# Expert weights kept in place and addressed by a register, in a kernel of attention, mixture of experts and SSM

## The chip, the core and the metric

The kernel runs on one NeuronCore of a Trainium2 chip. A core has five engines with instruction streams of their own: TensorE (PE in the profile; its weight loads are listed as PEld), VectorE (DVE), ScalarE (ACT), GpSimd (POOL) and SyncE (SP), which only starts transfers here. They meet at semaphores. The metric is the device time in microseconds of one execution, lower is better.

## The reference

The input `x` has 4 sequences of 512 tokens, 2048 tokens in all, of 256 floats. Four layers are added to it in turn, each fed with a layer norm of `x`:

```python
x = x + attention(layernorm(x))        # 16 heads, latent keys and values, rotary part, causal
x = x + ffn(layernorm(x))              # the expert layer, below
x = x + ssm(layernorm(x))              # projection, conv, selective scan over 64 heads, gated norm, projection
x = x + ffn(layernorm(x))              # the same expert layer again

def ffn(x):                            # 8 experts, 2 per token
    g = softmax(x @ Wg + bg)                         # [tokens, 8]
    topv, topi = top_k(g, 2)
    h = gelu(x @ W1[e] + b1[e])                      # 256 -> 512, for expert e
    h = gelu(h @ W2[e] + b2[e])                      # 512 -> 512
    y = h @ W3[e] + b3[e]                            # 512 -> 256
    return sum over the two chosen e of topv[e] * y[e]
```

The reference computes all eight experts for each token and weighs six of them with zero; the kernel computes the two that count. All is in float32.

## The kernel before, in words

The stages run one after the other with a barrier between them. `ffn_stage` is called twice, as `ffn1` and `ffn2`; in the trace the first goes from 443 to 741 us and the second from 1254 us to the end. The change touches this function only.

**Products.** A float32 product is made of three float16 ones (`product3`, lines 112 to 117): each operand is split into a high and a low half, and high x high, high x low and low x high are summed in PSUM. A weight slab of one expert, high and low halves of W1, W2 and W3 side by side, is 2 MB, and eight of them (`W`, 128 KB in each of the 128 partitions) fit in SBUF.

**Prologue of a stage.** The layer norm is done in four groups of 512 tokens. For each group DVE makes the statistics (`statistics`, line 1263), DVE and ACT write the normalised rows `XN` (`normalise`), TensorE turns them (`turn`), ACT copies the high half and DVE the low half (`XTl`, line 1287), and TensorE makes the gate's logits. DVE calls `normalise` one group ahead of the group whose statistics it makes. SP stores `XN` to `xn_rows` in HBM in the meantime, as rows of 4 KB (`packed_rows`: four tokens lie side by side in one partition; `token_f` holds the token numbers that go with that order).

**Routing.** DVE picks two experts for each token, and counts and sorts the 4096 pairs of token and expert into units of 128 rows, each of one expert, at most 39 (`UNITS`). The list of the token in each row of each unit comes from 32 matmuls (line 1104) of one-hot matrices. DVE makes all 39-wide column matrices `at_col` in one instruction (line 1358), and then 32 row matrices `in_row` (line 1362), in which the token number stands instead of the one. DVE turns the result into integers `from_rows`, and Pool gathers the rows with indirect DMAs (`gather`, line 1033). `tile_expert` holds the expert of each tile.

**Tiles.** The units are worked off in 24 tiles: 15 wide ones of 256 rows and then 9 narrow ones of 128. All engines run through them unrolled, in this order on TensorE (`body(j)`): layer 2 of tile j, layer 1 of tile j+1, the turn of tile j+2's gathered rows (line 1116), layer 3 of tile j. Layers 1 and 2 use the weights as the stationary operand and stream 256 or 128 columns; layer 3 has the rows stationary and streams 256 columns of W3. A wide tile has 24 + 48 + 24 matmuls, a narrow one 24 + 48 + 12. ACT applies bias and gelu (line 1221), DVE splits the result into `hh` and `hl` (lines 1398, 1400) and adds the last bias (`finish`, line 1409, the last DVE step of a tile), and Pool scatters the rows of y to HBM (line 1040).

**Weights.** For each tile SP looks the expert up (`expert_of`, line 969: a load from `tile_expert` and two short register instructions), waits until the slab of tile j-8 is free, and loads the slab `j % 8` from HBM; tile 0's is loaded in two pieces (lines 1000, 1001), the others in one (line 1003). TensorE finds tile j's weights at a place known when the program is built. ACT and DVE look up the expert on their own, for their biases.

**Epilogue.** SP loads the rows of y back in eight pieces of half a megabyte (also `packed_rows`), and DVE adds them to `X`, weighed by the gate (line 1435); for two of the eight the last addition is Pool's.

## Time and profile before

| | |
|---|---|
| median of three runs | 1557.24 us |
| lowest and highest | 1556.91 and 1564.24 us |
| the profiled execution | 1557.24 us, span in the trace 1555.5 us |
| mean granted clock of TensorE | 0.897 of full speed |
| TensorE busy | 1230.6 us (79%), 13688 matmuls |
| DVE, Pool, ACT busy | 1003.2, 621.2, 617.3 us |
| moved by DMA | 209.89 MB |

The span is the time from the first to the last instruction of the profiled execution. "Busy" is the sum over an engine's instructions; an average over the whole span hides that the stages have different limits. In the page's forty slices TensorE stands at 9 tenths or more in slices 14 to 18 and 35 to 39, which are the tiles of the two expert stages, and the granted clock is at 9 tenths or more there too. Elsewhere the load is spread over DVE, Pool and ACT.

In the rows below a name such as `ffn_xs<-xn_rows,ffn_from_rows` says what an instruction writes and what it reads; in brackets stand the idle time ahead of it on its engine and what ended that time. "PEldq" and "SPq" are register instructions and DMA issues on the sequencer of TensorE and SP.

### The profile page before, as it was taken

To read this page: it belongs to the slowest core of one execution; us is meant where nothing else is said; L and a number is where in the kernel's file an instruction comes from. 1 tells how busy PE (TensorE), PEld (TensorE's weight loads), DVE (VectorE), ACT (ScalarE), POOL (GpSimd) and SP (SyncE) were. 2 spreads that over 40 slices of the span, in tenths; PEclk is the share of its full clock that TensorE was granted. 3 is DMA by queue.
4 is the path that set the end of the run, shared out by engine and by line. 5 is a ranking of instruction groups with operands and counts; after the bars stand their busy time and mean duration, and the time that the engine had idled before them with its cause. 6 is when DMAs were issued, how large, how long until landed. Compare 5 with 4: busy or idle time off the path is not lost. (4 is left out here: it accounts for less than half of the span.)

```text
span 1555.5 us, 35259 instructions
## 1 busy us (share of the span) xinstructions
PE 1230.6 (79%) x13688; PEld 936.0 (60%) x13688; DVE 1003.2 (64%) x2108; ACT 617.3 (40%) x1380; POOL 621.2 (40%) x540
## 2 busy tenths in 40 slices
PE   1789898989844999994456869888888846999992
PEld 1356665656533989883223436666666634898882
DVE  5478898888865555465586555766666465554565
ACT  4357676666641333342455631121111132333341
POOL 0245445454502333232304345775757502333322
PEclk8799999999965999997578968999999966999997
DMA  4656656666425976643100000000000036967634
GB/s 147 146 136 160 182 166 159 175 162 168 126 60 221 421 289 234 249 163 122 54 1 14 1 14 2 2 3 2 3 2 2 2 83 271 421 247 257 220 142 172
DMA packets 93701, 209.89 MB, mean 135 GB/s; under 512 B 33058, under 2 KB 64547, under 8 KB 87395
## 3 DMA queue, kind: packets, MB, share of 16 engines
q1 hardware_dynamic: 83938, 185.11, 36.4%
q0 software_dynamic: 7488, 20.46, 3.8%
q8 instruction: 109, 1.79, 0.5%
q10 hardware_dynamic: 2112, 2.10, 0.4%
q14 instruction: 54, 0.43, 0.1%
HBM read 152.84 MB, written 37.49 MB: 122 GB/s over the span
## 5 line engine op out<-in xcount | busy, mean ns | idle before, releaser
L1221 ACT ACTIVATE ffn_h<-ffn_bank,ffn_b 128x256 f32<-128x256 f32 (+1 forms) x384 | 144.7, 431 | 271.7 <-PE ffn_bank L117 268.6
L2190 POOL TENSOR_TENSOR ssm_GL<-ssm_L,ssml_G 128x512 f32<-128x512 f32 x128 | 164.9, 1298 | 109.5 <-DVE ssm_L L2099 109.5
L1398 DVE CAST ffn_hh<-ffn_h 128x512 f16<-128x512 f32 (+1 forms) x192 | 73.1, 381 | 185.9 <-ACT ffn_h L1221 185.1
L1033 POOL DMA_INDIRECT ffn_xs<-xn_rows,ffn_from_rows x78 | 78.5, 1007 | 271.2 <-PE ffn_bank L1116 184.7
L115 PE MATMUL ffn_bank<-ffn_hh,ffn_W 128*128 128x256 f16 (+1 forms) x768 | 180.2, 253 | 5.2 <-DVE ffn_hl L1400 5.0
L116 PE MATMUL ffn_bank<-ffn_hl,ffn_W 128*128 128x256 f16 (+1 forms) x768 | 180.0, 252 | 0.0
L117 PE MATMUL ffn_bank<-ffn_hh,ffn_W 128*128 128x256 f16 (+1 forms) x768 | 180.0, 252 | 0.0
L1955 PE MATMUL ssm_Y<-ssm_GL,ssmh_windows 64*32 64x64 f32 x4096 | 145.9, 224 | 8.6 <-POOL ssm_GL L2190 8.2
L2099 DVE TENSOR_TENSOR_SCAN ssm_L<-ssm_bank,ssmh_ident 128x512 f32<-128x512 f32 x128 | 151.2, 1209 | 1.7 <-PE ssm_bank L1938 1.6
L1955 PEld LDWEIGHTS ssm_Y<-ssm_GL,ssmh_windows 64*32 64x32 f32 x4096 | 125.0, 111 | 37.4 <-issue 25.8
L641 ACT ACTIVATE att_prob<-att_bank,att_nmax 128x512 f32<-128x512 f32 (+3 forms) x256 | 127.4, 526 | 29.8 <-DVE att_nmax L723 28.5
L730 DVE TENSOR_TENSOR att_ptl<-att_bank,att_pth 128x384 f16<-128x384 f32 (+1 forms) x192 | 114.0, 594 | 33.9 <-ACT att_pth L648 33.8
L2029 ACT ACTIVATE ssmh_windows<-ssml_dtx 128x64 f32<-128x64 f32 x128 | 32.7, 256 | 259.3 <-PE ssm_Y L1955 255.6
L648 ACT ACTIVATE att_pth<-att_bank 128x384 f16<-128x384 f32 (+1 forms) x192 | 101.5, 529 | 76.7 <-PE att_bank L588 76.7
L588 PE MATMUL att_bank<-main_identf,att_prob 128*128 128x128 f32 x640 | 99.2, 280 | 34.4 <-ACT att_prob L641 19.7
L1040 POOL DMA_INDIRECT y_rows<-ffn_y,ffn_to_rows x78 | 77.1, 988 | 122.3 <-DVE ffn_y L1409 87.0
L723 DVE TENSOR_REDUCE att_nmax<-att_bank 128x1 f32<-128x512 f32 (+3 forms) x256 | 117.6, 479 | 10.6 <-PE att_bank L578 10.3
L833 POOL TENSOR_TENSOR att_rope<-att_turned 128x512 f32<-128x512 f32 x36 | 45.7, 1269 | 193.4 <-DVE att_turned L768 134.9
L1400 DVE TENSOR_TENSOR ffn_hl<-ffn_h,ffn_hh 128x512 f16<-128x512 f32 (+1 forms) x192 | 113.8, 593 | 6.6
L588 PEld LDWEIGHTS att_bank<-main_identf,att_prob 128*128 128x128 f32 x640 | 71.8, 143 | 55.4 <-ACT att_prob L641 41.3
L115 PE MATMUL ffn_bank<-ffn_xTh,ffn_W 128*128 128x256 f16 (+1 forms) x384 | 92.4, 257 | 3.4 <-DVE ffn_xTl L1391 3.4
L116 PE MATMUL ffn_bank<-ffn_xTl,ffn_W 128*128 128x256 f16 (+1 forms) x384 | 92.3, 257 | 0.0
(348 smaller groups left out, 3186.3 us busy)
## 6 DMA issues: line engine op xcount, KB each, us to landing
ffn_W<-split_w SPq DMA_DIRECT2D x46, 2048.0 KB, 10.4
att_piece<-in_ffn_w SPq DMA_DIRECT2D x32, 512.0 KB, 5.4
split_w<-att_halves SPq DMA_DIRECT2D x32, 512.0 KB, 4.4
att_Q<-att_pair SPq DMA_DIRECT2D x64, 128.0 KB, 2.4
ffn_back<-y_rows SPq DMA_DIRECT2D x16, 512.0 KB, 7.2
att_KB<-att_krl SPq DMA_DIRECT2D x8, 512.0 KB, 5.5
att_Q<-att_pair SPq DMA_DIRECT2D x64, 64.0 KB, 2.1
xn_rows<-ffn_XN SPq DMA_DIRECT2D x8, 512.0 KB, 2.6
```

The source lines that it names most:

```text
L115: pe.matmul(out, ah, bh, start=start, stop=False)
L116: pe.matmul(out, ah, bl, start=False, stop=False)
L117: return pe.matmul(out, al, bh, start=False, stop=stop)
L588: ins = pe.transpose(bk[:, j * P:(j + 1) * P], prob[:, g % 2, at + j * P:at + (j + 1) * P], identf[:, :])
L641: ins = act.activation(prob[:, g % 2, p_at[i]:p_at[i] + n], bank[bk][:, at:at + n], ACT.Exp, bias=nmax[:, g % 2, i:i + 1])
L723: ins = dve.tensor_reduce(nmax[:, g % 2, i:i + 1], bank[bk][:, at:at + (i + 1) * P], AX.X, ALU.max, negate=True)
L730: dve.tensor_tensor(ptl[:, g % 2, at:at + n], bank[5 + (3 * g + c) % 2][:, 0:n], pth[:, g % 2, at:at + n], ALU.subtract).then_inc(pT_low, 1)
L1221: ins_ = act.activation(h[layer][:, m, 0:n], bank[1 + 2 * layer + u][:, (m % 2) * n:(m % 2 + 1) * n], ACT.Gelu, bias=bias[:, ds(e + m, 1)])
L1400: dve.tensor_tensor(hl[layer][:, half, 0:n], h[layer][:, half, 0:n], hh[layer][:, half, 0:n], ALU.subtract).then_inc(h_low[layer], 1)
L1955: ins = pe.matmul(Y[out_rows, q // 2 * 2 + par, q % 2, i, :], windows[rows, p % WINDOWS, x, i, at:at + GROUP], GL[rows, p % RING, x, i, :] ...
L2099: dve.tensor_tensor_scan(flat(L[:, p % RING, :, :, :]), bank[p % 2][:, :], ident8[:, :], 0.0, ALU.mult, ALU.add).then_inc(scan_done, 1)
L2190: pool.tensor_tensor(GL[:, p % RING, :, :, :].rearrange("p x i n -> p x (i n)"), L[:, p % RING, :, :, :].rearrange("p x i n -> p x (i n)") ...
```

## The change

Five things change in `ffn_stage`.

1. The slab of expert e now has a fixed place e in `W`, which is loaded once per stage: expert 0 at the stage's start, 1 and 2 behind the biases, 3 to 7 when the rows of tile 1 are gathered. SP looks nothing up any more; after its last issue it waits for the eight loads in turn and raises `experts_in` after each. TensorE looks up the tile's expert (`expert_of`), waits for `experts_in` above that expert, and addresses the weights with the register `w`, a byte offset in `W`, which is declared as bytes for it.
2. `tiles` runs the first twelve tiles in a loop of six turns with two tiles each, and the last twelve unrolled.
3. The one-hot columns `at_col` are made in 32 pieces, with the token number in them; Pool makes 24 (`POOL_HOT`), DVE 8. The `in_row` matrices hold plain ones.
4. `xn_rows` is stored and y is loaded back in rows of 1 KB (`group_rows`), and `token_f` numbers the tokens that way.
5. DVE calls `normalise(g)` in the turn of group g.

```diff
-        W = t.at("W", [P, NE * 2 * WCOLS], F16, w_at)
+        W = t.at("W", [P, NE * 4 * WCOLS], U8, w_at)
...
         def tiles(eng, body):
-            for j in range(NTILE):
+            with eng.Fori(0, NB) as m:
+                for par in range(2):
+                    body(m * 2 + par, par, 2)
+            for j in range(2 * NB, NTILE):
                 body(j, j % 2, min(2, NTILE - 1 - j))
 
         def expert_of(eng, j):
-            return eng.value_load(tile_expert[0:1, j:j + 1], min_val=0, max_val=NE - 1)
-
-        def tile_weights(j):
-
-            return W[:, j % NE * 2 * WCOLS:(j % NE + 1) * 2 * WCOLS]
+            at = tile_expert[0:1, j:j + 1] if isinstance(j, int) else tile_expert[0:1, ds(j, 1)]
+            return eng.value_load(at, min_val=0, max_val=NE - 1)
...
+            def expert(e):
+                sp.dma_start(W[:, e * 4 * WCOLS:(e + 1) * 4 * WCOLS].bitcast(F16), split_w[e, :, :]).then_inc(weights[e], 16)
+
+            expert(0)
             for g in range(G):
                 sp.wait_ge(norm_dve, g + 1)
                 sp.wait_ge(norm_act, g + 1)
-                sp.dma_start(packed_rows(xn_rows[1:, :], g), XN[:, g * TB:(g + 1) * TB, :]).then_inc(xn_stored, 16)
+                sp.dma_start(group_rows(xn_rows[1:, :], g), XN[:, g * TB:(g + 1) * TB, :]).then_inc(xn_stored, 16)
...
-            sp.wait_ge(tiles_ready, 1)
-            for j in range(NTILE):
-                src = split_w[ds(expert_of(sp, j), 1), :, :].rearrange("e p n -> p (e n)")
-                if j >= NE:
-
-                    sp.wait_ge(y_psum, j - NE + 1)
-                if j == 0:
...
-                else:
-                    sp.dma_start(tile_weights(j), src).then_inc(weights[j % NE], 16)
+            expert(1)
+            expert(2)
+            sp.wait_ge(xs_loaded[1], 32)
+            for e in range(3, NE):
+                expert(e)
+            for e in range(NE):
+                sp.wait_ge(weights[e], 16)
+                sp.sem_inc(experts_in, 1)
...
             pool.wait_ge(made, 11)
+            pool.wait_ge(col_ready, 1)
+            for i in range(POOL_HOT):
+                pool.tensor_scalar(at_col[:, i, :], cols16[:, :], col_f[:, i:i + 1], token_f[:, i % NT:i % NT + 1], ALU.is_equal,
+                                   ALU.mult).then_inc(pool_hot, 1)
+
...
             for i in range(PAIR):
+                if i < POOL_HOT:
+                    pe.wait_ge(pool_hot, i + 1)
                 pe.wait_ge(hot_ready, i + 1)
...
-            def high_low(j, at, n):
-                w = tile_weights(j)
-                return w[:, at:at + n], w[:, at + WCOLS:at + WCOLS + n]
+            def high_low(w, at, n):
+
+                return (W[:, ds(w + 2 * at, 2 * n)].bitcast(F16), W[:, ds(w + 2 * (at + WCOLS), 2 * n)].bitcast(F16))
...
             def layer1(j):
-                n = width(j)
-                if j:
-                    loaded_weights(j)
-                else:
-                    pe.wait_ge(first_in, 16)
+                e, n = expert(j), width(j)
+                pe.wait_ge(experts_in, e + 1)
                 pe.wait_ge(xT_low, j + 1)
+                w = e * (4 * WCOLS)
...
-            normalise(0)
             for g in range(G):
+                normalise(g)
                 if g + 2 < G:
                     statistics(g + 2)
...
-                if g + 1 < G:
-                    normalise(g + 1)
...
-            dve.tensor_tensor(at_col[:, :, :], cols16[:, :].unsqueeze(1).broadcast_to([P, PAIR, C]),
-                              col_f[:, :].unsqueeze(2).broadcast_to([P, PAIR, C]), ALU.is_equal)
...
             for i in range(PAIR):
-                dve.tensor_scalar(in_row[:, i, :], rows16[:, :], row_f[:, i:i + 1], token_f[:, i % NT:i % NT + 1], ALU.is_equal,
-                                  ALU.mult).then_inc(hot_ready, 1)
+                if i >= POOL_HOT:
+                    dve.tensor_scalar(at_col[:, i, :], cols16[:, :], col_f[:, i:i + 1], token_f[:, i % NT:i % NT + 1],
+                                      ALU.is_equal, ALU.mult)
+                dve.tensor_scalar(in_row[:, i, :], rows16[:, :], row_f[:, i:i + 1], None, ALU.is_equal).then_inc(hot_ready, 1)
```

The instructions of three engines show where they moved. First TensorE, in the narrow tiles of `ffn1`: the last groups of a layer 2 and the start of the next tile's layer 1. Before:

```order
L115 MATMUL ffn_bank<-ffn_hh_8400,ffn_W 128x128
L116 MATMUL ffn_bank<-ffn_hl_8402,ffn_W 128x128
L117 MATMUL ffn_bank<-ffn_hh_8400,ffn_W 128x128
L115 MATMUL ffn_bank<-ffn_xTh,ffn_W 128x128 [waits ffn1_xT_low,ffn1_weights0]
L116 MATMUL ffn_bank<-ffn_xTl,ffn_W 128x128
L117 MATMUL ffn_bank<-ffn_xTh,ffn_W 128x128
```

And the same place after the change (lines 116 to 118 are `product3` now; `L978` is the lookup, and `L1145` the base that is worked out from it):

```order
L116 REGISTER_ALU
L116 MATMUL ffn_bank<-ffn_hh_8400,ffn_W 128x128
L117 MATMUL ffn_bank<-ffn_hl_8402,ffn_W 128x128
L118 REGISTER_ALU
L118 MATMUL ffn_bank<-ffn_hh_8400,ffn_W 128x128
L978 TENSOR_LOAD ffn_tile_expert
L978 ISA x2
L1145 REGISTER_ALU
L116 ISA [waits ffn1_xT_low,ffn1_experts_in]
L116 MATMUL ffn_bank<-ffn_xTh,ffn_W 128x128
L117 MATMUL ffn_bank<-ffn_xTl,ffn_W 128x128
L118 REGISTER_ALU
```

Each group of three products has two register instructions now, one ahead of its first and one ahead of its third product, and between two layers stands the lookup, with the wait on a register instruction instead of the matmul.

SP, from the stores of the normalised rows on, before (the last four rows come once for each further tile):

```order
L986 DMA xn_rows<-ffn_XN 128x1024 [waits ffn1_norm_act,ffn1_norm_dve] x4
L988 DMA ffn_b<-in_L_ffn_b 128x32x1 x2
L990 DMA ffn_b3b<-in_L_ffn_b 128x2048
L969 TENSOR_LOAD ffn_tile_expert [waits ffn1_tiles_ready]
L969 ISA x2
L1000 ISA
L1000 DMA ffn_W<-split_w 128x2x1024
L1001 ISA
L1001 DMA ffn_W<-split_w 128x2x3072
L969 TENSOR_LOAD ffn_tile_expert
L969 ISA x2
L1003 ISA
```

And after:

```order
L988 DMA ffn_W<-split_w 128x8192
L994 DMA xn_rows<-ffn_XN 128x4x256 [waits ffn1_norm_act,ffn1_norm_dve] x4
L996 DMA ffn_b<-in_L_ffn_b 128x32x1 x2
L998 DMA ffn_b3b<-in_L_ffn_b 128x2048
L988 DMA ffn_W<-split_w 128x8192 x2
L988 DMA ffn_W<-split_w 128x8192 [waits ffn1_xs_loaded1]
L988 DMA ffn_W<-split_w 128x8192 x4
L1011 DMA ffn_back<-y_rows 128x4x256 [waits ffn1_weights0,ffn1_weights1,ffn1_weights2,ffn1_weights3,ffn1_weights4,ffn1_weights5,ffn1_weights6,ffn1_weights7,ffn1_y_stored1,ffn1_y_stored0]
```

The lookups and the 24 loads behind them are gone from SP; three loads stand ahead of the routing and five behind the first gathers, and the waits that raise `experts_in` stand between the last of them and the loads of y.

DVE, at the one-hot matrices. Before:

```order
L1357 CAST ffn_col_f<-ffn_slot_i 128x32 [waits ffn1_ordered]
L1358 TENSOR_TENSOR ffn_at_col<-ffn_cols,ffn_col_f 128x1248 [waits ffn1_ordered]
L1360 SCALAR_TENSOR_TENSOR ffn_row_f<-ffn_col_f,ffn_slot_f 128x32
L1362 TENSOR_SCALAR ffn_in_row<-ffn_rows,ffn_row_f,ffn_token_f 128x128 [waits ffn1_ordered]
L1362 TENSOR_SCALAR ffn_in_row<-ffn_rows,ffn_row_f,ffn_token_f 128x128 x31
```

After, the pair of the last two rows comes eight times:

```order
L1368 CAST ffn_col_f<-ffn_slot_i 128x32 [waits ffn1_ordered]
L1370 SCALAR_TENSOR_TENSOR ffn_row_f<-ffn_col_f,ffn_slot_f 128x32 [waits ffn1_col_ready]
L1375 TENSOR_SCALAR ffn_in_row<-ffn_rows,ffn_row_f 128x128 [waits ffn1_ordered]
L1375 TENSOR_SCALAR ffn_in_row<-ffn_rows,ffn_row_f 128x128 x23
L1373 TENSOR_SCALAR ffn_at_col<-ffn_cols,ffn_col_f,ffn_token_f 128x39
L1375 TENSOR_SCALAR ffn_in_row<-ffn_rows,ffn_row_f 128x128
```

The large instruction is gone from DVE, and the other 24 pieces stand on Pool, ahead of its first gather.

## Rows read from the trace of the kernel before

**Rows 1.** Line 1409, two stretches: instruction, count, ns min/median/max, first to last start us

```profile
L1409 DVE TENSOR_TENSOR ffn_y<-ffn_bank,ffn_b3b x14: 690/690/692, 512.8 to 654.5; 128x512 f32<-128x512 f32 x14
...
L1409 DVE TENSOR_TENSOR ffn_y<-ffn_bank,ffn_b3b x10: 423/425/691, 664.8 to 718.2; 128x256 f32<-128x256 f32 x9, 128x512 f32<-128x512 f32 x1
```

**Rows 2.** A wide and a narrow tile: length, PE, PEld, DVE, ACT, POOL, clock, DMA, GB/s

```profile
512.80:523.70 10.90, 10.90 (x102) 9.81 (x101) 5.77 (x10) 3.85 (x9) 4.29 (x5) 1.00 1.00 417
670.69:676.69 6.00, 5.92 (x91) 5.29 (x88) 3.63 (x10) 2.71 (x9) 1.63 (x2) 1.00 0.99 403
```

**Rows 3.** Weight loads, narrow tile, in time: start, length, what, idle and releaser

```profile
684.87 0.10 PEld L115 LDWEIGHTS ffn_bank<-ffn_xTh,ffn_W 128*128 128x128 f16 x1
...
686.21 0.20 PEld L1116 LDWEIGHTS ffn_bank<-main_identf,ffn_xs 128*128 128x128 f32 x2
686.77 0.10 PEld L115 LDWEIGHTS ffn_bank<-ffn_W,ffn_hh 128*128 128x128 f16 x1 [0.35 <-DVE ffn_hl L1400]
...
688.53 0.10 PEld L115 LDWEIGHTS ffn_bank<-ffn_hh,ffn_W 128*128 128x128 f16 x1 [0.56 <-DVE ffn_hl L1400]
```

**Rows 4.** Waits of TensorE, 440 to 780 us: total us, times, longest

```profile
PE ffn_bank L1116 <- DMA ffn_xs<-xn_rows,ffn_from_rows: 9.2, 1, 9.2
```

**Rows 5.** TensorE's register instructions, SSM projection; columns as in rows 1

```profile
L115 PEldq FUSED_REGOPS  x2: 46/46/46, 881.5 to 881.8; - x2
...
L116 PEldq ALU_OP  x2: 32/34/36, 881.6 to 881.9; - x2
...
L1565 PEldq ALU_OP  x2: 32/32/32, 882.0 to 882.1; - x2
...
L1574 PEldq FUSED_REGOPS  x1: 42/42/42, 882.2 to 882.2; - x1
...
L1597 PEldq FUSED_REGOPS  x4: 46/46/46, 892.5 to 892.9; - x4
```

**Rows 6.** SP: expert lookup and whole weight loads; columns as in rows 1

```profile
L969 SPq TENSOR_LOAD <-ffn_tile_expert x1: 288/288/288, 485.6 to 485.6; - x1
...
L1003 SPq DMA_DIRECT2D ffn_W<-split_w x46: 337/338/849, 486.3 to 1480.7; - x46
```

**Rows 7.** One-hot columns to first product, in time; last, line 1033's landing

```profile
472.64 1.46 DVE L1358 TENSOR_TENSOR ffn_at_col<-ffn_cols,ffn_col_f 128x1248 f16<-128x1248 f16 x1
...
474.24 7.23 DVE L1362 TENSOR_SCALAR ffn_in_row<-ffn_rows,ffn_row_f,ffn_token_f 128x128 f16<-128x128 f16 x32
...
484.52 0.95 POOL L1033 DMA_INDIRECT ffn_xs<-xn_rows,ffn_from_rows  x1 [0.30 <-issue]
...
487.02 0.95 POOL L1033 DMA_INDIRECT ffn_xs<-xn_rows,ffn_from_rows  x1 [0.30 <-issue]
...
491.46 1.09 PE L1116 MATMUL ffn_bank<-main_identf,ffn_xs 128*128 128x128 f32 x4 [9.18 <-DMA ffn_xs<-xn_rows,ffn_from_rows]
...
494.23 0.37 PE L115 MATMUL ffn_bank<-ffn_xTh,ffn_W 128*128 128x256 f16 x1 [1.69 <-DVE ffn_xTl L1391]
...
DMA to landing us min/median/max: 3.1/7.2/7.9
```

**Rows 8.** `XTl` in ln2's stage, then the first expert stage; as rows 1

```profile
L204 DVE TENSOR_TENSOR ssmi_XTl<-ln_bank,ssmi_XTh x8: 678/685/692, 753.5 to 764.3; 128x512 f16<-128x512 f32 x8
...
L1287 DVE TENSOR_TENSOR ffn_XTl<-ffn_bank,ffn_XTh x8: 680/691/692, 453.6 to 460.7; 128x512 f16<-128x512 f32 x8
```

**Rows 9.** A small Pool instruction: count, busy us, mean ns, idle before

```profile
L1022 POOL IOTA ffn_cols<- 128x39 f16 x2 | 0.3, 165 | 0.0
```

**Rows 10.** DVE with and without Pool's additions; columns as in rows 2

```profile
728.00:732.00 4.00, 0.00 (x0) 0.00 (x0) 3.90 (x3) 1.71 (x4) 3.44 (x2) 0.50 1.02 411
...
736.00:740.00 4.00, 0.00 (x0) 0.00 (x0) 3.90 (x11) 0.00 (x0) 0.00 (x0) 0.50 0.00 0
```

**Rows 11.** Transfers: count, KB each, us from issue to landing

```profile
out<-main_X ACTq DMA_DIRECT2D x4, 512.0 KB, 3.0
...
xn_rows<-ffn_XN SPq DMA_DIRECT2D x8, 512.0 KB, 2.6
```

More of the change, by code:

```diff
@@ L11 @@
 I32 = mybir.dt.int32
+U8 = mybir.dt.uint8
 ALU = mybir.AluOpType
@@ L931, in ffn_stage @@
         loaded, biases = sem("loaded"), sem("biases")
-        weights, first_in = [sem(f"weights{i}") for i in range(NE)], sem("first_in")
+        weights = [sem(f"weights{e}") for e in range(NE)]
+        experts_in = sem("experts_in")
         ordered, made, cleared = sem("ordered"), sem("made"), sem("cleared")
@@ L949, in ffn_stage @@
         block = t.block()
-        units = lambda j: 1 if j >= WIDE else 2
+        NB = (WIDE - 2) // 2
+        units = lambda j: 1 if isinstance(j, int) and j >= WIDE else 2
         width = lambda j: units(j) * P
@@ L1022, in _ @@
             pool.iota(cols16[:, :], [[1, C]], base=0, **exact).then_inc(made, 1)
[L1023 removed]
+            pool.iota(token_f[:, :], [[P, NT]], base=1, channel_multiplier=1, allow_small_or_imprecise_dtypes=True).then_inc(made, 1)
             pool.wait_ge(cleared, 3)
@@ L1154, in layer3 @@
             def layer3(j):
+                w = expert(j) * (4 * WCOLS)
                 pe.wait_ge(h_low[1], 2 * j + 2)
```

34 lines of the change are left out of this document (17 added, 17 removed).

## The prediction, made before the changed kernel had run

> **What bounds the kernel now.** I read the waits of TensorE over the stretch of the first expert stage first, then the busy table of single stretches, then single lines. A stage (from 443 to 741 us, and again from 1254 us to the end) is a serial prologue of some 50 us, 24 tiles, and an epilogue of some 20 us. The tile tail is the place to look at: line 1409 runs once at each tile's end, and its starts give the pace. Fourteen wide tiles take (654.5 - 512.8)/13 = 10.90 us each, nine narrow ones (718.2 - 664.8)/9 = 5.93 us each [rows 1]. In the wide ones TensorE has no gap: 96 products and 4 transposes fill the 10.90 us, 0.109 us a product. In a narrow one it is busy 5.92 of 6.00 us, also at full clock [rows 2]. A narrow tile is a loop of two parts. Layer 1's 24 products take 686.21 - 684.87 = 1.34 us, 0.167 for three, so the 48 of layer 2 take 2.67, and from the end of layer 1 to the start of the next layer 2 pass 688.53 - 686.21 = 2.3 us, in which weight loads wait 0.35 and 0.56 us for DVE's `hl` [rows 3]. In the prologue TensorE waits 9.2 us for the first gathered rows [rows 4].
>
> **The register steps.** This decides the case. After the change W stands still and the address comes from a register, so between TensorE's products stand register instructions: per group of three, one ahead of the first product and one ahead of the third. No product of the old stages has such a step, but the loop of the SSM projection has. There the sequencer's steps start at 881.5, 881.6, 881.8, 881.9, 882.0, 882.1 and 882.2 us, one to six products between them; the ALU_OP itself is 32 ns. Six steps in 0.7 us: 0.117. Four others take 892.5 to 892.9: 0.13 [rows 5]. The three plain ones after 881.9 are 0.10 to 0.11 apart. I take 0.115 us a step, whatever lies between.
> - Wide tiles: two steps are 0.23 us against 3 x 0.109 = 0.33 us of products. Hidden, cost 0. The cover is that 0.10 us per group: 24 groups of layers 1 and 2 give 2.4 us a tile, against three table lookups of 0.6 us (below), each with a wait behind it that was met at least 0.7 us ahead (the 10.90 us has no gap). If it were gone, each 0.01 us a group costs 24 x 15 x 2 x 0.01 = 7 us.
> - Narrow tiles: 0.23 against 0.167. Layer 2 has 32 steps: 3.68 - 2.67 = 1.01 us. Layer 1 has 16: 1.84 - 1.34 = 0.50 us. Layer 3 streams 256 columns and stays hidden.
> - The lookup of the tile's expert now stands on TensorE too, between layer 2 and the next layer 1. On SP the same lookup begins at 485.6, and two short register instructions (some 0.1 us together) and the load at 486.3 follow [rows 6]: 0.6 us. With two more register steps (the semaphore's value, the base) it is 0.83 us. Where the sequencer is the bound no backlog hides it, so all of it counts.
> - The waits for `h_low0` and `xT_low` now stand on register instructions. What was queued ready behind a waiting product is queued only afterwards: 2 x 0.115 = 0.23 us.
> Together 2.57 us a narrow tile, x 9 x 2 stages = **+46.3**. Nearest ends: 0.10 and 0.13 a step, lookup fully hidden or 0.9: 1.3 to 3.4 a tile, +23 to +61.
>
> The Trainium skill ("Advanced Engine Details and Errata", Engine Queue Depths) gives TensorE a queue of 64. No row here shows it full in a narrow tile. By it 32 pairs of load and product would be 1.8 us of backlog and would cover the lookup; 0.83 x 18 = 15 us would go and the time be some 1593. The backlog must first form, and 0.23 against 0.167 doesn't form one, so I don't go by it.
>
> **The other parts**, per stage:
> - Weights: eight loads instead of 24, issued by SP without a lookup. The first product waits for `xTl` [rows 7] and later ones for `hl` [rows 3], none for a load of W, so the traffic saved is worth nothing by itself. The first tile changes. Its gather's second half, issued 484.52, is in use at 491.46 because 4 MB of weights move at once (the four gathers land after 3.1 to 7.9 us). With experts 0 to 2 in before, 3.1 us does: 487.6, and the first product, 2.77 us later in the trace, at 490.4. But it now waits for `experts_in`, which SP raises only after tile 1's gather (487.02 + 3.1 = 490.1) and five issues at 0.34 us and a gap, 0.4 each (up to 0.85) [rows 6, 7]: 492.1 against 494.23. **-2.1**, ends -3.8 and +0.2.
> - `normalise` is no longer a group ahead. ln2's stage of this kernel has that very order: its eight `XTl` go from 753.5 to 764.3 (10.8 us), those here from 453.6 to 460.7 (7.1) [rows 8]. Of the 3.7 us one cast of 1.3 (weights alongside) is not of the order: **+2.4**, ends 1.1 and 3.7. It is on the path, the routing starts from the last logits.
> - One-hot columns: DVE loses the op of 1.46 us [rows 7] and gets eight small ones, 0.16 each by the nearest shape [rows 9]: -0.2. Pool makes 24 beside DVE's 24 rows. 24 x 0.165 = 4.0 us is less than DVE's 24 x 0.226 (32 in 7.23) = 5.4, so alone it hides. But while Pool adds at the end, DVE starts 3 ops in 4 us, and 11 once Pool is through [rows 10]. If each Pool op holds DVE, 24 x 0.165 = 4.0 us. I take half: **+1.8**, ends -0.2 and +3.8. What is late behind it: `from_rows`, Pool's own gather, the tiles.
> - The skill names the same port ("Advanced Engine Details and Errata", GPSIMD Details): Pool shares a read and a write interface with DVE, in conflict only in a 2-port mode or with two SBUF inputs. The additions of rows 10 have two, the one-hot op has one tensor input. Whether it runs 2-port no row shows; if not, the term is -0.2 and the time 4 us lower.
> - Rows of 1 KB instead of 4 KB: half a megabyte lands in 3.0 us (the output's) against 2.6 [rows 11]. The stores hide, Pool waits later for `from_rows`. At the end the first loads start DVE's row of 14 us: **+0.5**, ends 0 and 1.9 (0.4 x 8, less what DVE's queue hides).
> - Loops: six turns of two tiles. The steps of rows 5 lie right behind such a turn of the SSM loop, and its products ran on: 0. For code that must be fetched anew I leave 2.5 us.
>
> Per stage -2.1 + 2.4 + 1.8 + 0.5 = +2.6, twice +5.2. Sum 46.3 + 5.2 = 51.5. The profiled execution took 1557.24 us, 1.7 around its span of 1555.5, and is the median of the three. 1557.2 + 51.5 = 1608.7; I say **1608**.
>
> **Rivals.**
> - Register steps overlap with the array (the queue absorbs them). For: in the SSM loop no product is late by one; those products last 0.216 us, so this is weak. Then only the +5.2 remain: 1562, no change by the bound (0.5%, 8 us, is what a measurement here can tell).
> - Faster: steps hidden, and the first tile at its best. Place: the gather at 484.52. It decides if SP's five issues aren't in its way and Pool doesn't hold DVE: -3.8 - 0.2 + 1.1 = -2.9 a stage, and per tile the 0.35 + 0.56 us of waits shorten without the weights' traffic by up to 0.3 x 9. -5.6 x 2: 1546. Against: the `hl` waits are chains of ACT and DVE, no DMA in them.
> - A dynamic product costs a step more, 0.2 us (881.6 to 881.8 is one such). A group is 0.4 us: wide +0.07 x 24 x 15 = 26 us, narrow (0.23 x 24 + 1.06) x 9 = 59 a stage: 1557 + 170 + 5 = 1732.
> - The clock falls to its lower level (1.2 GHz) in the narrow tiles, since the array stands still a third of the time. In rows 2 it is at the upper one (1.00). Layer 2 48 x 0.111 = 5.3, layer 1 2.7, layer 3 and transposes 3.0, lookup 0.8: 11.8 against 5.93, +5.9 x 18 = 106, + 5: 1668.
> - Change that doesn't do what it says: the narrow tiles' products keep static addresses. The order of instructions excludes it (register rows stand between them).
>
> **How the numbers follow.** Forecast 0.70 (own range 1585 to 1632, from the ends above), hidden steps 0.08, faster 0.05, dearer product 0.06, clock 0.11. Leaving out the dearest, the two low ones, and thin ends: 1572 to 1668. Slower 0.70 + 0.06 + 0.11 = 0.87, same 0.08, faster 0.05.
>
> **What would show it.** Narrow tiles at 8.5 us by the y line's starts, wide ones still at 10.9; register rows on TensorE 0.11 to 0.12 apart; three narrow weight loads every 0.23 us; a gap of about 0.9 us ahead of layer 1; the clock at 1.00 there. First product 2 us earlier after `from_rows`; last `XTl` 2.4 us later; DVE's 24 rows slower than 5.4 us or not. I am wrong in the main if narrow tiles stay under 7 us, or wide ones leave 10.9.

## The result, and the profile after

The changed kernel takes 1610.28 us (median of four runs, 1610.17 to 1614.36), the kernel before 1558.91 us over its four: a ratio of 1.0331, interval 1.0299 to 1.0363. It is 3.3% slower. The forecast was 1608, range 1572 to 1668.

The profiled execution took 1614.81 us, 57.6 more than that of before. 4.4 us of these lie ahead of `ffn1`, in code that is the same in both: in the thirteen traces of this study that stage starts anywhere from 442.1 to 448.2 us. The two stages hold nearly all of the rest, 26.4 and 26.3 us, which is 52.7 and agrees with the 51.4 between the medians.

The page of the kernel after:

```profile
span 1613.1 us, 38540 instructions
...
PE 1262.7 (78%) x13688; PEld 954.0 (59%) x13689; DVE 1002.6 (62%) x2123; ACT 617.8 (38%) x1381; POOL 645.1 (40%) x588
...
PEclk9899999999857999998577958999999858999997
...
ffn_W<-split_w SPq DMA_DIRECT2D x16, 2048.0 KB, 11.0
```

The weights are moved sixteen times now (eight a stage) instead of 48, the total falls from 209.89 to 142.58 MB, and no tile is quicker for it. TensorE's clock in the slices of the tiles is where it was. The tile ends (line 1421 now), as in [rows 1]:

```profile
L1421 DVE TENSOR_TENSOR ffn_y<-ffn_bank,ffn_b3b x14: 691/692/693, 522.8 to 664.3; 128x512 f32<-128x512 f32 x14
...
L1421 DVE TENSOR_TENSOR ffn_y<-ffn_bank,ffn_b3b x10: 424/425/692, 675.0 to 747.9; 128x256 f32<-128x256 f32 x9, 128x512 f32<-128x512 f32 x1
```

Fourteen wide tiles take (664.3 - 522.8)/13 = 10.88 us each, as before. The nine narrow ones take (747.9 - 675.0)/9 = 8.1 us instead of 5.93, and that is 19.5 us a stage. Single stretches, as in [rows 2] (length, then busy us and count of PE, PEld, DVE, ACT, POOL, then clock, DMA share, GB/s), of a wide tile and of the seven narrow tiles in the middle:

```profile
580.00:590.92 10.92, 10.92 (x103) 9.83 (x101) 5.87 (x10) 3.84 (x10) 3.97 (x5) 1.00 0.16 48
682.30:740.90 58.60, 52.03 (x603) 43.56 (x602) 25.11 (x69) 19.12 (x62) 10.75 (x11) 1.00 0.09 28
```

The seven take 58.6 us, 8.37 each, at full clock. In the wide tile TensorE is busy throughout. Now one narrow tile from close by, its weight loads in time as in [rows 3], at the start of layer 2, at its end, at the start of the next layer 1, and at the starts of the turn, of layer 3 and of the next layer 2:

```profile
715.37 0.10 PEld L116 LDWEIGHTS ffn_bank<-ffn_hh,ffn_W 128*128 x1 [0.39 <-issue]
...
715.60 0.10 PEld L116 LDWEIGHTS ffn_bank<-ffn_hh,ffn_W 128*128 x1
...
715.82 0.10 PEld L116 LDWEIGHTS ffn_bank<-ffn_hh,ffn_W 128*128 x1
...
716.11 0.10 PEld L116 LDWEIGHTS ffn_bank<-ffn_hh,ffn_W 128*128 x1
...
719.12 0.10 PEld L118 LDWEIGHTS ffn_bank<-ffn_hh,ffn_W 128*128 x1
720.10 0.10 PEld L116 LDWEIGHTS ffn_bank<-ffn_xTh,ffn_W 128*128 x1 [0.89 <-issue]
...
721.85 0.20 PEld L1126 LDWEIGHTS ffn_bank<-main_identf,ffn_xs 128*128 128x128 f32 x2
722.03 0.10 PEld L116 LDWEIGHTS ffn_bank<-ffn_W,ffn_hh 128*128 128x128 f16 x1
...
723.71 0.10 PEld L116 LDWEIGHTS ffn_bank<-ffn_hh,ffn_W 128*128 x1 [0.39 <-issue]
```

Three loads take 0.225 us (715.37, 715.60, 715.82) where before they took 0.167, and the fourth group came 0.06 us late (716.11). Layer 2 lasts 3.8 us from 715.37 to behind 719.12, and 0.98 us pass between the starts of its last load (719.12) and of layer 1's first (720.10). "issue" in the brackets says that no semaphore ended a wait of the load itself; the waits stand on register instructions now. The `xTl` that layer 1 waits for had been written by 715.61 us, so it wasn't that either. The sequencer's rows for the same stretches (count, then ns shortest/middle/longest, then first to last start):

```profile
L116 PEldq ALU_OP  x4: 32/32/32, 716.1 to 716.7; - x4
...
L978 PEldq TENSOR_LOAD <-ffn_tile_expert x1: 299/299/299, 719.2 to 719.2; - x1
...
L978 PEldq SEQ_ASSERT  x1: 18/18/18, 719.7 to 719.7; - x1
```

Four of the steps ahead of a first product start from 716.1 to 716.7, 0.2 us from one to the next and with one of the other kind between them; by the loads' 0.225 it is 0.1125 a step, though an `ALU_OP` itself lasts 32 ns. The lookup begins at 719.2, and its last part at 719.7; the base, the wait and the first step follow.

The prologue of `ffn1`, in time (start, length):

```profile
479.63 0.19 DVE L1370 SCALAR_TENSOR_TENSOR ffn_row_f<-ffn_col_f,ffn_slot_f 128x32 f32<-128x32 f32 x1
479.79 12.51 POOL L1049 TENSOR_SCALAR ffn_at_col<-ffn_cols,ffn_col_f,ffn_token_f 128x39 f16<-128x39 f16 x24 [30.11 <-DVE ffn_col_f L1368]
479.86 4.09 DVE L1375 TENSOR_SCALAR ffn_in_row<-ffn_rows,ffn_row_f 128x128 f16<-128x128 f16 x24
...
492.94 0.20 DVE L1381 CAST ffn_from_rows<-ffn_bank 128x39 int32<-128x39 f32 x1 [5.43 <-PE ffn_bank L1114]
...
498.29 1.09 PE L1126 MATMUL ffn_bank<-main_identf,ffn_xs 128*128 128x128 f32 x4 [4.92 <-DMA ffn_xs<-xn_rows,ffn_from_rows]
...
501.25 2.60 SPq L988 DMA_DIRECT2D ffn_W<-split_w  x5
...
504.04 0.39 PE L116 MATMUL ffn_bank<-ffn_xTh,ffn_W 128*128 128x256 f16 x1 [4.67 <-SPq L1006]
```

The same steps stand in [rows 7]. To read both kernels alike I cut each stage at six events and compare (us, `ffn1` of the two profiled executions):

| stretch | before | after | difference | forecast |
|---|---|---|---|---|
| first statistics to last `XTl` | 17.4 | 19.9 | +2.5 | +2.4 |
| to the first row matrix | 13.5 | 12.2 | -1.3 | |
| to `from_rows` | 7.7 | 13.1 | +5.4 | (both) +1.8 |
| to the first turned row | 9.5 | 5.35 | -4.1 | |
| to the first product | 2.8 | 5.75 | +3.0 | (both) -2.1 |
| to the end of tile 0 | 18.6 | 18.8 | +0.2 | 0 |
| 14 wide intervals | 151.9 | 152.2 | +0.3 | 0 |
| 9 narrow intervals | 53.4 | 72.9 | +19.4 | +23.1 |
| to the last addition | 22.8 | 23.9 | +1.1 | +0.5 |
| stage | 297.7 | 324.1 | +26.4 | +25.7 |

In `ffn2` no stretch stands more than 0.6 us elsewhere.

### The profile page after: what moved, and what is told of

Same layout as the page of the kernel before. It is cut to its first block and busy times, and to the rows that moved or that the text cites. A ratio compares the mean times of both kernels' runs of the same rounds, so it can differ in the third digit from the quotient of the medians.

```text
span 1613.1 us, 38540 instructions
## 1 busy us (share of the span) xinstructions
PE 1262.7 (78%) x13688; PEld 954.0 (59%) x13689; DVE 1002.6 (62%) x2123; ACT 617.8 (38%) x1381; POOL 645.1 (40%) x588
## 2 busy tenths in 40 slices
DMA packets 97493, 142.58 MB, mean 88 GB/s; under 512 B 32513, under 2 KB 76290, under 8 KB 95042
## 5 line engine op out<-in xcount | busy, mean ns | idle before, releaser
L116 PE MATMUL ffn_bank<-ffn_hh,ffn_W 128*128 128x256 f16 (+1 forms) x768 | 191.7, 252 | 6.7 <-DVE ffn_hl L1412 4.5
L117 PE MATMUL ffn_bank<-ffn_hl,ffn_W 128*128 128x256 f16 (+1 forms) x768 | 191.9, 252 | 0.0
L118 PE MATMUL ffn_bank<-ffn_hh,ffn_W 128*128 128x256 f16 (+1 forms) x768 | 191.6, 252 | 0.0
L589 PE MATMUL att_bank<-main_identf,att_prob 128*128 128x128 f32 x640 | 99.5, 281 | 35.8 <-ACT att_prob L642 19.4
L116 PE MATMUL ffn_bank<-ffn_xTh,ffn_W 128*128 128x256 f16 (+1 forms) x384 | 97.9, 257 | 22.1 <-issue 12.6
L117 PE MATMUL ffn_bank<-ffn_xTl,ffn_W 128*128 128x256 f16 (+1 forms) x384 | 97.9, 257 | 0.0
```

Of the source, the lines that this page charges most:

```text
L116: pe.matmul(out, ah, bh, start=start, stop=False)
L117: pe.matmul(out, ah, bl, start=False, stop=False)
L118: return pe.matmul(out, al, bh, start=False, stop=stop)
L589: ins = pe.transpose(bk[:, j * P:(j + 1) * P], prob[:, g % 2, at + j * P:at + (j + 1) * P], identf[:, :])
```

## Experiments

Eleven kernels were run. Each keeps all of the changed kernel but what is named, except the last two, which start from the kernel before. The stretches of the table above are read from each trace; where one run stands without repeats, they count and not its time. The kernels of experiments 1 to 3 multiply with wrong weights, as their expectations say, and are for timing only.

### 1. No address from a register

```diff
-                e, n = expert(j), width(j)
-                pe.wait_ge(experts_in, e + 1)
+                n, at_slab = width(j), slab(j)
+                pe.wait_ge(experts_in, slab_in(j))
...
-                w = e * (4 * WCOLS)
+                w = at_slab * (4 * WCOLS)
```

`slab` gives a number known when the program is built, in layers 2 and 3 too, and `slab_in` is 1, 2 or 8.

Expected: 

> The changed kernel, but TensorE takes the weights of tile j from a slab whose place is known when the program is built (slab 0 or 1 by the tile's parity in the loop, j modulo 8 after it), and looks no expert up, so the tiles are multiplied with other experts' weights. All else of the change stays. Theory (register steps and lookup on TensorE's sequencer are the whole loss of the tiles): narrow tiles return from 8.4 to 5.9 us, a stage from first to last tile from 225 to 205 us, the time is 1610 - 2 x 19.7 = 1571 us. Rival (the tiles are slower since weights and rows meet in memory in another way, or since the loads come late): narrow tiles stay over 7 us, 1600 or more.

Measured: 1575.9 us (1574.69 and 1577.11), ratio to before 1.0107 (1.005 to 1.0164). The tile ends of `ffn1`:

```profile
L1434 DVE TENSOR_TENSOR ffn_y<-ffn_bank,ffn_b3b x10: 424/425/692, 673.0 to 726.0; 128x256 f32<-128x256 f32 x9, 128x512 f32<-128x512 f32 x1
```

Nine intervals in 53.0 us, 5.89 each, against 5.93 in the kernel before. In both kernels the fourteen wide intervals sum to 151.9 to 152.3 us. A stage takes 304.7 and 303.9 us instead of 324.1 and 324.0. So the residence of the weights, their place, and the loads at another time cost no tile anything; the loss in narrow tiles is all in what the sequencer does for the register. The two stages together are 39.5 us shorter, against 39.4 expected. Nor does a narrow tile gain more than 0.05 us from the missing traffic, where the prediction's faster rival had up to 0.3. The time is 5 us over the 1571 all the same, and 2.3 of these lie in the SSM layer between the stages, whose code is the same (515.5 us here, 513.2 in the changed kernel; in the thirteen traces it takes 512 to 517). No row places the rest.

### 2 and 3. One and three register steps in a group of three products

```diff
 # one step
-                return (W[:, ds(w + 2 * at, 2 * n)].bitcast(F16), W[:, ds(w + 2 * (at + WCOLS), 2 * n)].bitcast(F16))
+                high = W[:, ds(w + 2 * at, 2 * n)].bitcast(F16)
+                return high, high
 # three steps
+            def other(w, at):
+                return W[:, ds(w + 2 * at + P, 2 * P)].bitcast(F16)
...
+                pe.matmul(out, ah, bh, start=start, stop=False)
+                pe.matmul(out, al, bh, start=False, stop=False)
+                return pe.matmul(out, third, bl, start=False, stop=stop)
```

In the kernel with three steps `third` is what `other` returns, in layers 1 and 2; layer 3 stays as it is. The traces have 1, 2 and 3 register instructions to a group.

Expected, one step: 

> The changed kernel, but in layers 1, 2 and 3 the low half of the weights is replaced by the high half again, so that the address of the third product is that of the first and one register step stands in a group of three products instead of two; the small correction term is wrong. The lookup stays. Theory (a group takes the longer of its products and its steps of 0.1125 us): 0.1125 against 0.167 in narrow tiles, so three weight loads return to 0.167 us, layer 2 from 3.86 to 2.7 us, layer 1 from 1.83 to 1.35; and as the sequencer now runs ahead by 0.055 us a group, 0.9 us in layer 2, most of the lookup's 0.84 us is covered: narrow tiles of 5.9 to 6.8 us, I take 6.2; time 1610 - 18 x 2.2 = 1571. Rival (every product with an address from a register is dearer, whatever stands between them): narrow tiles stay at 8.4, time 1610.

Expected, three steps: 

> The changed kernel, but in layers 1 and 2 the third product of each group reads weights at an address of its own (half a block further on, so the correction term is wrong), which makes three register steps a group. Theory: a group takes 3 x 0.1125 = 0.34 us in narrow tiles: layer 2 5.4 us instead of 3.86, layer 1 2.7 instead of 1.83, a narrow tile 10.8 instead of 8.4. In wide tiles 0.34 is more than the products' 0.327, so nothing covers the three lookups of a tile in the loop: some 12 us instead of 10.9 there. Time 1610 + 18 x 2.4 + 24 x 1.1 = 1680. Rival (cost by product): no change, 1610.

Measured: 1577.9 and 1699.3 us. The tile ends of `ffn1`, first of the kernel with one step, narrow tiles:

```profile
L1422 DVE TENSOR_TENSOR ffn_y<-ffn_bank,ffn_b3b x10: 423/424/692, 674.9 to 729.0; 128x256 f32<-128x256 f32 x9, 128x512 f32<-128x512 f32 x1
```

then of the kernel with three, wide and narrow tiles:

```profile
L1430 DVE TENSOR_TENSOR ffn_y<-ffn_bank,ffn_b3b x14: 690/691/692, 520.7 to 677.6; 128x512 f32<-128x512 f32 x14
...
L1430 DVE TENSOR_TENSOR ffn_y<-ffn_bank,ffn_b3b x10: 424/424/692, 689.8 to 789.0; 128x256 f32<-128x256 f32 x9, 128x512 f32<-128x512 f32 x1
```

Narrow tiles take 54.1/9 = 6.0 us with one step, 8.1 with two, 99.2/9 = 11.0 with three. The rival, a product that is dear because its address comes from a register, would have left all three alike, since all have the same 24 + 48 such products. Wide tiles take 10.9, 10.9 and (677.6 - 520.7)/13 = 12.1 us: there a group of products lasts 0.327 us, so two steps are hidden and three are not. With one step the lookup is nearly hidden as well. This is the weight loads of that kernel at the end of a layer 2:

```profile
713.00 0.10 PEld L118 LDWEIGHTS ffn_bank<-ffn_hh,ffn_W 128*128 x1
...
713.16 0.10 PEld L118 LDWEIGHTS ffn_bank<-ffn_hh,ffn_W 128*128 x1
713.48 0.10 PEld L116 LDWEIGHTS ffn_bank<-ffn_xTh,ffn_W 128*128 x1 [0.22 <-issue]
```

Every third load starts 0.16 to 0.17 us behind the last (713.00, 713.16), and the gap for the lookup is 0.22 us instead of 0.89. A sequencer that needs 0.11 of each 0.167 us gets 0.05 ahead per group, 0.9 us over the 16 groups of a layer 2, and most of the lookup is covered by that. Expected were 6.2 us a tile. The two stages took 305.1 and 304.4 us, 38.5 less than in the changed kernel, 1 short of the forecast; the other 6 us by which this single run misses 1571 lie outside the stages, where the code is the same.

Three steps took 19 us more than expected (1699 against 1680). Some 13 of these are in wide tiles and the first tile (12.1 us where 12 was a guess, and the last two wide ones and tile 0 as well, which I had left out), some 7 in narrow ones (11.0 where 10.8 was said, and `ffn2` like it). Nearly all of the latter is the clock: most full tiles take the 10.7 to 10.9 us that were forecast, and two in each stage take 12.3 to 12.4. Two neighbouring narrow tiles of that kernel, columns as in rows 2:

```profile
711.40:722.30 10.90, 10.16 (x87) 8.29 (x85) 3.68 (x11) 2.77 (x9) 1.96 (x2) 0.84 0.08 25
722.30:734.70 12.40, 11.61 (x92) 9.07 (x91) 3.62 (x11) 2.77 (x9) 1.96 (x2) 0.86 0.11 27
```

The granted clock is 0.84 and 0.86 there, a mix of the two levels of 1.2 and 2.4 GHz, where a group of three products takes 0.34 us. In the tile of 10.90 us the lower level falls mostly on layer 1, whose pace is the register steps', and costs little; in the longer tile it falls on layer 3, whose twelve products take 2.35 us (731.64 to 733.99) instead of 1.2. With 0.225 in the changed kernel the clock was 1.00.

### 4. The lookup twice

```diff
+                expert_of(pe, j)
                 e, n = expert(j), width(j)
```

Expected: 

> The changed kernel, with the lookup of the expert made twice ahead of each layer 1. Theory (in narrow tiles no backlog hides it): each narrow tile is longer by the second lookup, 0.6 us, wide tiles stay at 10.9: time 1610 + 18 x 0.6 = 1621. Rival (TensorE's queue of waiting products covers a lookup, and the loss is in the steps alone): narrow tiles stay at 8.4, 1610.

Measured: 1630.1 us. The wide tiles stayed at 10.92. In `ffn1` nine narrow intervals took 78.4 us instead of 72.9, 0.6 a tile on the mean, and in `ffn2` 82.4. The tile ends of `ffn1`, then the first load of a layer 1 at full clock:

```profile
L1422 DVE TENSOR_TENSOR ffn_y<-ffn_bank,ffn_b3b x10: 424/425/693, 674.2 to 752.6; 128x256 f32<-128x256 f32 x9, 128x512 f32<-128x512 f32 x1
...
714.40 0.10 PEld L116 LDWEIGHTS ffn_bank<-ffn_xTh,ffn_W 128*128 x1 [1.57 <-issue]
```

The gap ahead of layer 1 is 1.57 us instead of 0.89, 0.68 more for one lookup where 0.6 was said. Both stages' middle tiles:

```profile
690.90:745.50 54.60, 45.46 (x515) 38.30 (x515) 21.47 (x59) 16.35 (x53) 8.79 (x9) 0.97 0.09 26
1535.10:1592.60 57.50, 48.79 (x516) 42.29 (x515) 21.49 (x59) 16.35 (x53) 8.79 (x9) 0.85 0.09 25
```

54.6 us for six tiles at a clock of 0.97, and 57.5 for six at 0.85: the second stage lost some 4 us more than the first, which goes with the lower clock. The stages are 15 us longer than in the changed kernel, against 11 expected; the rest of the 1630 lies outside them. The rival falls: with two register steps to a group no backlog covers a lookup in narrow tiles. The state of the prediction's clock rival, to which it gave a chance of 0.11, is near, though here only in part of the tiles. It is nearer still than one lookup: in the kernel of experiment 6, whose narrow tiles are those of the changed kernel, the last tile of `ffn1` took 7.89 us instead of 6.98, and that of `ffn2` 8.33:

```profile
731.55:739.44 7.89, 6.01 (x59) 4.54 (x57) 1.86 (x6) 1.25 (x4) 0.97 (x1) 0.86 0.06 19
1568.20:1576.53 8.33, 6.50 (x59) 4.78 (x57) 1.86 (x5) 1.25 (x4) 0.97 (x1) 0.82 0.05 18
```

### 5. `normalise` one group ahead

```diff
+            normalise(0)
             for g in range(G):
-                normalise(g)
...
+                if g + 1 < G:
+                    normalise(g + 1)
```

Expected: 

> The changed kernel with DVE's normalise called one group ahead again, as before. Theory (the order on DVE costs the prologue 2.4 to 2.6 us a stage): from the first statistics to the last XTl 17.4 us instead of 19.9, the time some 5 us lower, 1605. Rival (the 2.6 us come from the weight load and the 1 KB stores that run beside the layer norm): the stretch stays at 19.9 us and the time at 1610.

Measured: 1604.7 us, the stretch 17.38 us in both stages instead of 19.9. The eight `XTl`, as in [rows 8], of the changed kernel:

```profile
L1300 DVE TENSOR_TENSOR ffn_XTl<-ffn_bank,ffn_XTh x8: 680/691/692, 458.1 to 467.7; 128x512 f16<-128x512 f32 x8
```

and of this one:

```profile
L1300 DVE TENSOR_TENSOR ffn_XTl<-ffn_bank,ffn_XTh x8: 680/692/692, 453.0 to 460.1; 128x512 f16<-128x512 f32 x8
```

9.6 us from first to last against 7.1. The order alone costs 2.5 us a stage, the loads and stores beside it nothing.

### 6. Column matrices on DVE

```diff
-            for i in range(POOL_HOT):
-                pool.tensor_scalar(at_col[:, i, :], cols16[:, :], col_f[:, i:i + 1], token_f[:, i % NT:i % NT + 1], ALU.is_equal,
-                                   ALU.mult).then_inc(pool_hot, 1)
...
+            dve.tensor_tensor(at_col[:, :, :], cols16[:, :].unsqueeze(1).broadcast_to([P, PAIR, C]),
+                              col_f[:, :].unsqueeze(2).broadcast_to([P, PAIR, C]), ALU.is_equal)
```

Expected: 

> The changed kernel with the one-hot columns made by DVE in one instruction again and the token number in the row matrices, as before; Pool makes none. Theory (Pool's 24 pieces of 0.53 us are the chain, DVE isn't slowed by them): the stretch from the first row matrix to from_rows returns from 13.1 to 7.7 us, the stretch before it grows from 12.2 to 13.5, 4.0 us a stage less in sum, time 1602. Rival (the port that DVE and Pool share was the cost): then DVE's row matrices would have been slower beside Pool than alone, above 0.17 us each; alone, without the token product, they can't be read here, but with it they should be 0.226 as before in both theories, so it is the trace of the changed kernel that speaks (24 in 4.1 us), and this run only prices the whole: the same 8 us.

Measured: 1606.0 us; the two stretches took 13.55 and 7.73 us, as before the change, 4.0 us a stage less than with Pool. What the changed kernel's Pool instructions took, while DVE was at work and after it had ended its own:

```profile
L1049 POOL TENSOR_SCALAR ffn_at_col<-ffn_cols,ffn_col_f,ffn_token_f x14: 509/536/627, 479.8 to 486.6; 128x39 f16<-128x39 f16 x14
...
L1049 POOL TENSOR_SCALAR ffn_at_col<-ffn_cols,ffn_col_f,ffn_token_f x10: 506/506/798, 487.1 to 491.8; 128x39 f16<-128x39 f16 x10
```

0.536 us beside DVE and 0.506 alone, and DVE's first 24 row matrices took 4.09 us beside it, 0.17 each. So working side by side costs Pool 6%. This trace doesn't have DVE's row matrices without Pool; experiment 8 has one, and by it DVE loses at most 0.02 us on some of them. The Trainium skill ("Advanced Engine Details and Errata", GPSIMD Details) names conflicts with DVE instructions in a 2-port mode or with two SBUF inputs. The row matrices have one tensor input, and the small cost agrees with the rule if they don't run in a 2-port mode, which no row shows. Pool is simply slow at its own instruction: 24 x 0.53 = 12.7 us.

### 7. Rows of 4 KB

```diff
-                sp.dma_start(group_rows(xn_rows[1:, :], g), ...)
+                sp.dma_start(packed_rows(xn_rows[1:, :], g), ...)       # the loads of y and token_f too
```

Expected: 

> The changed kernel with xn_rows stored and y loaded in rows of 4 KB again. Theory (short rows cost the loads of y 0.5 to 1 us a stage and nothing ahead): from the last tile's end to the last addition 22.8 us instead of 23.3 to 23.9, all else as it is: 1608 to 1610. Rival (the rows of 1 KB also slow the layer norm or make the gathers quicker): the layer norm's stretch falls below 19.9, or the gather's rises above 5.4.

Measured: 1610.9 us. The epilogue took 22.96 and 22.88 us, against 23.9 and 23.3 in the changed kernel and 22.8 and 22.9 before; the layer norm and the gathers stayed at 19.9 and 5.3 to 5.5. 1 KB rows cost 0.4 to 1.0 us a stage, at the end only. All thirteen traces agree: from the last tile's end the epilogue takes 22.8 to 23.15 us with 4 KB rows and 23.15 to 24.0 with 1 KB.

### 8. Pool makes 16, and `experts_in` is raised early

```diff
-    POOL_HOT = 3 * PAIR // 4
+    POOL_HOT = PAIR // 2
...
             sp.wait_ge(xs_loaded[1], 32)
+            for e in range(3):
+                sp.wait_ge(weights[e], 16)
+                sp.sem_inc(experts_in, 1)
             for e in range(3, NE):
                 expert(e)
```

Expected: 

> The changed kernel with two edits that act in different stretches: Pool makes 16 of the 32 column matrices instead of 24 (DVE 16), and SP raises experts_in for experts 0 to 2, whose loads are long in, ahead of its five last issues and not behind them. Theory: 16 x 0.53 = 8.5 us on Pool, and DVE 5.5 + 16 x 0.19 = 8.5, so from the first row matrix to from_rows 8.8 us instead of 13.1; and the first product comes when xTl is there, 3.0 us behind the first turned rows instead of 5.75. A stage is 7 us shorter, time 1596. Rival for the first (a port shared by the two engines): no gain from the split, as DVE's pieces would be slowed by Pool's. Rival for the second (weights 1 or 2 or xTl are late anyway): the first product stays 5 us or more behind.

Measured: 1600.0 us, stages of 318.1 and 317.4 us, 6.0 and 6.6 shorter, where 7 was said. From the first row matrix to `from_rows` 9.40 us (expected 8.8): half the matrices on each engine are still 0.3 us behind what DVE alone does, 12.18 + 9.40 against 13.54 + 7.73. The first product followed the first turned row by 3.14 us instead of 5.75, and its wait for SP fell from 4.7 to 2.1 us. In time:

```profile
474.96 8.32 POOL L1052 TENSOR_SCALAR ffn_at_col<-ffn_cols,ffn_col_f,ffn_token_f 128x39 f16<-128x39 f16 x16 [30.09 <-DVE ffn_col_f L1371]
...
478.69 0.26 DVE L1378 TENSOR_SCALAR ffn_in_row<-ffn_rows,ffn_row_f 128x128 f16<-128x128 f16 x1
478.87 0.33 DVE L1376 TENSOR_SCALAR ffn_at_col<-ffn_cols,ffn_col_f,ffn_token_f 128x39 f16<-128x39 f16 x1
...
483.32 0.24 DVE L1378 TENSOR_SCALAR ffn_in_row<-ffn_rows,ffn_row_f 128x128 f16<-128x128 f16 x1
483.48 0.28 DVE L1376 TENSOR_SCALAR ffn_at_col<-ffn_cols,ffn_col_f,ffn_token_f 128x39 f16<-128x39 f16 x1
```

Pool is done at 483.28 us and DVE's last piece ends behind 483.9, so with 16 each DVE is the later of the two. The pieces that DVE starts after Pool's end also price the sharing: the one at 483.32 is followed by the next after 0.16 us, the one at the same place of an earlier turn, beside Pool, after 0.18 (478.69 to 478.87). Two row matrices in three are at 0.16 beside Pool too.

### 9. No loop

```diff
-            with eng.Fori(0, NB) as m:
-                for par in range(2):
-                    body(m * 2 + par, par, 2)
-            for j in range(2 * NB, NTILE):
+            for j in range(NTILE):
```

Expected: 

> The changed kernel with all 24 tiles unrolled, no loop on any engine. Theory (the turns of the loop are hidden behind TensorE's waiting products in wide tiles): the first twelve intervals between tile ends stay at 131.0 us in sum, the time at 1610. Rival (the loop's jumps cost, or spare the fetching of code): 131 us becomes 129 or less, or 133 or more, or the waits of narrow tiles change.

Measured: 1614.4 us in one run; the first twelve intervals sum to 130.99 us in both stages, against 130.8 and 131.4 with the loop, and the other stretches stand as in the changed kernel. The loop costs and brings nothing.

### 10 and 11. From the kernel before: later loads, and expert 0 ahead

```diff
 # 10
+                if j == 1:
+                    sp.wait_ge(xs_loaded[1], 32)
 # 11
+            sp.dma_start(tile_weights(0), split_w[0, :, :]).then_inc(weights[0], 16)     # at the stage's start
...
-            for j in range(NTILE):
+            sp.wait_ge(xs_loaded[1], 32)
+            for j in range(1, NTILE):
```

Expected, 10: 

> The kernel before with one wait: SP loads tile 0's weights as before and holds the load of tile 1 and all behind it until tile 1's rows are gathered. Theory (the gathers landed late since weights moved beside them): 2 MB beside them instead of 4 and more, so from from_rows to the first turned row 7 us instead of 9.4; tile 1's weights, issued some 7 us later, are needed 20 us after that, so no tile waits. Time 1557 - 2 x 2.4 = 1552.5. Rival (the gathers take what they take, or tile 0's own weights are the rival load): 9.4 us stays, time 1557.

Expected, 11: 

> The kernel before, with tile 0's weights taken to be those of expert 0 (as they are for these inputs) and loaded at the stage's start, and all other tiles' loads held until tile 1's rows are gathered. This takes the useful part of the change without addresses from registers. Theory: as in the changed kernel 5.3 us from from_rows to the first turned row instead of 9.4, and the first product 2.8 to 3.1 us behind it; nothing else moves, narrow tiles stay at 5.9: a stage 4 us shorter, time 1557.4 - 8 = 1549. Rival (the seven slabs loaded late hold up tiles 1 to 7, as each of 2 MB takes 5 us and more): tiles 1 to 7 are over 10.9 us and the gain is lost, 1557 or more.

Measured: with the hold alone 1561.2 us, ratio 1.0008 (0.999 to 1.0025), no change; with expert 0 ahead 1550.0 us, ratio 0.9945 (0.9927 to 0.9963): half a per cent less, clear of noise, though short of the 2% that would count as faster. The first turned row of `ffn1` in kernel 10:

```profile
495.75 1.09 PE L1118 MATMUL ffn_bank<-main_identf,ffn_xs 128*128 128x128 f32 x4 [8.62 <-DMA ffn_xs<-xn_rows,ffn_from_rows]
```

and in kernel 11, with the first product behind it:

```profile
486.20 1.09 PE L1113 MATMUL ffn_bank<-main_identf,ffn_xs 128*128 128x128 f32 x4 [5.11 <-DMA ffn_xs<-xn_rows,ffn_from_rows]
488.98 0.37 PE L115 MATMUL ffn_bank<-ffn_xTh,ffn_W 128*128 128x256 f16 x1 [1.69 <-DVE ffn_xTl L1385]
```

The wait for gathered rows was 9.2 us before [rows 4]; it is 8.6 and 5.1 here. It is tile 0's own 2 MB, already in flight, that the gathers are late beside, so holding what is behind it gains 0.6 us only, and my theory of experiment 10 put the blame on the wrong load. In kernel 11 nothing moves beside the gathers, stages take 294.0 and 294.2 us instead of 297.7, and tiles 1 to 7 stay at 10.92: the late loads hold up no tile. This version is the quickest of the kernels here; it holds where expert 0 has rows enough for the first wide tile, as with these inputs, and would have to load that tile's weights again where it hasn't.

## Why the prediction was right, and where its terms were off

The time came within 3 us and the narrow tiles gave most of the loss, as forecast; that it came so close is in part luck. For the two stages the narrow tiles added 39.1 us where 46.3 were said, three quarters of the loss and not nine tenths, and all else 13.6 where 5.2 were said: two errors of opposite sign and much the same size.

- **Register steps in narrow tiles.** Right in mechanism; 19.4 us a stage instead of 23.1. Per full tile +2.41 (8.37 against 5.96 for the same seven before) where 2.57 was said. The lookup widened the load-to-load gap ahead of layer 1 to 0.98 us from 0.06 (+0.92, 0.83 forecast), layer 2 grew by some 1.2 (1.01 forecast: besides 16 x 0.225 = 3.6 us, some groups came 0.06 us late, as the one at 716.11 did), and layer 1 by 0.4 (0.50 forecast). What the sum lacked is a wait for DVE's `hl` that gets shorter. These are loads of a usual narrow tile before, at the starts of the turn, of layer 3 and of the next layer 2:

```profile
692.51 0.21 PEld L1116 LDWEIGHTS ffn_bank<-main_identf,ffn_xs 128*128 128x128 f32 x2
692.99 0.10 PEld L115 LDWEIGHTS ffn_bank<-ffn_W,ffn_hh 128*128 128x128 f16 x1 [0.27 <-DVE ffn_hl L1400]
...
694.43 0.10 PEld L115 LDWEIGHTS ffn_bank<-ffn_hh,ffn_W 128*128 128x128 f16 x1 [0.23 <-DVE ffn_hl L1400]
```

  From the turn to layer 3 pass 0.48 us there and 0.18 after the change (721.85 to 722.03): the longer layer 1 gives DVE time to finish, which saves 0.3 and was not in the sum. From layer 3's start to the next layer 2 pass 1.44 and 1.68 us (722.03 to 723.71), and that 0.24 is what the 0.23 for the two waits had said. The larger part of the miss is the count: I took nine tiles as alike. The first interval took 7.3 us: its layer 2 still ran at the products' pace, 2.68 us, so the sequencer had a lead from the wide tiles, though the gap ahead of layer 1 was already 0.82. The last took 7.0, as it has no layer 1 and no lookup; only seven are full: 7 x 2.41 + 1.3 + 1.2 = 19.4.
- **Wide tiles** hidden, as forecast, and experiment 3 shows where the cover ends: 3 x 0.1125 = 0.34 us against 0.327.
- **The queue's rule.** The step's price needed no limit of the queue. Against the rule the prediction set that a backlog must first form; experiment 2 shows both halves: with two steps none forms and the gap is 0.89 us, with one it forms and 0.22 us is left. The Trainium skill's queue of 64 ("Advanced Engine Details and Errata", Engine Queue Depths) is not contradicted by that: a depth covers nothing until the sequencer gets ahead. By the prediction's estimate from that depth 15 us would have gone; the trace didn't show them gone.
- **`normalise`**: +2.5 against +2.4, confirmed by experiment 5.
- **One-hot columns**: +4.0 a stage against +1.8, beyond even my upper end of 3.8. The failed step is Pool's instruction: I took 0.165 us from the nearest small shape, an iota [rows 9], which has no input; the tensor-scalar instruction takes 0.53. The port, on which I had spent the argument, costs DVE some 0.1 us over its 24 rows, one in three being 0.02 us late. The right order of thought is the other way round: first the instruction's own length, then its contention.
- **First tile**: -1.2 against -2.1, two stretches together. The gather's part came as worked out, though not for the reason given, 4 MB of weights in flight: by experiments 10 and 11 it is the 2 MB of tile 0 that count. SP's five issues took 2.6 us (501.25 to 503.85) where five times 0.4 was said, and experiment 8 shows what raising `experts_in` first gives: 2.6 us.
- **Rows of 1 KB**: +1.1 and +0.4 against +0.5, within its ends. **Loops** 0, by experiment 9.

Of the rivals, "steps hidden" and "dearer product" fall with experiments 1 to 3, and "faster" with the narrow tiles; its gain per tile did not come with experiment 1 either. The clock stayed at 1.00, but experiments 3, 4 and 6 reach the state in which it doesn't.
